# Graph attention on one core: key one-hots of four chunks by one comparison, nine gather places where there were six, and the row split moved to VectorE

## The chip, the cores and the metric

The kernel runs on one core of a Trainium2 chip. The time is the device time of one launch in microseconds (us), the median of several runs. The engines are TensorE (PE in the rows, its weight loads PEld), VectorE (DVE), ScalarE (ACT), GpSimd (POOL) and SyncE (SP, which here only issues DMAs).

## The reference

A graph of 3125 nodes and 103125 edges (sorted by destination) goes through four residual blocks, each `x = layernorm(x + block(x))`. The first three blocks (SAGE, a gated unit, GCN) use a dense adjacency matrix that the kernel builds first. The fourth block is what the change touches: three graph attention layers.

```
def _gat_conv(h_in, src, dst, eattr, W, a_src, a_dst, We, a_e, b, n_nodes):
    h = h_in @ W
    alpha = (h @ a_src)[src] + (h @ a_dst)[dst] + eattr @ We @ a_e
    alpha = leaky_relu(alpha, 0.2)
    m = segment_max(alpha, dst)
    ea = exp(alpha - m[dst])
    coef = ea / segment_sum(ea, dst)[dst]
    return segment_sum(h[src] * coef[:, None], dst) + b
skip = x
```

The three layers go from 128 to 80, 80 and 128 features with a relu between; the last adds `skip`, the block's own input.

## The kernel before

The edges stand in 816 chunks of 128 (one edge per partition), four chunks to a quad, 204 quads. Because edges are sorted by destination, a chunk's destinations lie in a window of 8 columns (WIN), and a quad's in 20 (REG). A layer has three stages.

**Pick.** For each edge the source's attention term is fetched. SyncE broadcasts a piece of the edges' low source bits (`e_lo`, 384 KB each, four places), VectorE compares it with the partition number (`one_hot`, L1379), TensorE multiplies (L1659), VectorE masks and reduces (L1386, L1390): 68 rounds. Beside it ScalarE scales the node rows (L1594), and they are split into three bf16 parts for a table in DRAM, `h_tab`: the leading part by ScalarE (L1597), the rest by GpSimd (L1315), the middle part by ScalarE (L1599), the last by GpSimd (L1317), then a store (L1601). GpSimd next issues 25 scatter DMAs of the destination terms (L1321), clears `gat_acc` (L1325), waits for the scatters, and begins to gather.

**Soft-max.** Scans and elementwise work on VectorE over 128x816, with three small DMAs through DRAM that turn the layout.

**Sum.** 144 of the quads are "tabled", 60 are "gathered" in 30 pairs. Each super-group is six runs of 4 tabled quads, with a pair between runs. For a tabled quad, VectorE makes `sum_key_hot` (a one-hot over 25 high source values times 8 window places, 200 keys, for each of the four chunks: L1476) and `sum_lo_coef` (one-hot of the low source bits times the coefficient, two f16 parts: L1466); eight matmuls (four chunks, two parts) of 200 columns build a table in PSUM (L1740), ScalarE copies it (L1633), and per batch of 12 quads TensorE contracts the tables with the nodes (50 fp32 matmuls of 240 columns, L1703), spread over the next batch after its first two quads. VectorE adds each quad's 20 columns to `gat_acc` (L1501). For a pair, GpSimd gathers the 8 chunks' rows of `h_tab` by 8 indirect DMAs (L1335) into a ring of `SLOTS` = 6 places of one pair each; VectorE makes two small tiles (L1484, L1490), TensorE does 24 short matmuls (L1722), VectorE adds four windows (L1515).

The orders are written by hand. On VectorE, quad c's turn makes the key and coefficient tiles of quad c+2; both rings have 3 places, so VectorE cannot run more than that ahead of TensorE. GpSimd's gathers of pair p wait for pair p-6's matmuls. On TensorE the pair's matmuls stand in the same queue as the quads', so a pair whose rows have not landed holds all that is behind it.

The adjacency stage at the start of the kernel builds its tables in the same manner, but its key tile is already made by one comparison of 800 elements (L358), with the four chunks innermost (`[KEYS, 4]`); its matmuls are L449.

Of the kernel before, what the change touches and what calls it, by code (L numbers as in the profile page):

```python
# [5 lines left out]
P = 128  # L6
# [49 lines left out]
SLOTS = 6  # L56
# [83 lines left out]
def gnn_kernel(nc, t, out):  # L140
# [771 lines left out]
    with ExitStack() as stack:  # L912
# [4 lines left out]
        with nc.Block() as block:  # L917
# [25 lines left out]
            def _(pool):  # L943
# [8 lines left out]
            def _(dve):  # L952
# [4 lines left out]
                last.then_inc(wxx_zeroed, 1)  # L957
                dve.wait_ge(loaded, 16 * loads)
# [65 lines left out]
    hi_hot = gb("hi_hot", [P, CH, NT], U8)  # L1024
# [191 lines left out]
    for l, (din, _) in enumerate(LAYERS):  # L1216
# [30 lines left out]
        with ExitStack() as stack, nc.Block() as block:  # L1247
# [15 lines left out]
            key_hot = kb("sum_key_hot", [P, SUM_KEY_RING, 4, KEYS], BF16)  # L1263
# [16 lines left out]
            def _(sp):  # L1280
                sp.dma_start(place[:], d_place).then_inc(landed, 16)
                sp.dma_start(row_f[:], d_row).then_inc(landed, 16)
                with sp.Fori(0, TIMES) as i:
                    for k in range(4):
# [3 lines left out]
                                     .partition_broadcast(P)).then_inc(pick_landed[k], 16)  # L1288
                passes = sp.value_load(passes_i[0:1, 0:1], min_val=1, max_val=passes_most)
                with sp.Fori(0, passes) as s:  # L1290
# [6 lines left out]
                    for made, most in ((key_made, 4 * TABLED), (parts_made, 2 * TABLED), (built, TABLED),  # L1297
# [14 lines left out]
            def _(pool):  # L1312
                nc.gpsimd.memset(row_parts[:, :, ROW - 1:ROW], 0.0)
                pool.wait_ge(leading_made, 1)
                nc.gpsimd.tensor_tensor(row_rest, nodes[:], part_of_row(0), ALU.subtract).then_inc(rest_made, 1)  # L1315
                pool.wait_ge(middle_made, 1)
                nc.gpsimd.tensor_tensor(part_of_row(2), row_rest, part_of_row(1), ALU.subtract  # L1317
                                        ).then_inc(parts_split, 1)
# [7 lines left out]
                pool.wait_ge(scattered, 16 * NT)  # L1326
# [578 lines left out]
```

## Time and profile before

| what | us |
|---|---|
| median of 3 runs (2471.44 to 2477.62) | 2476.71 |
| the profiled execution | 2470.59 |
| its span | 2468.9 |
| busy: PE, DVE, POOL | 1790.2, 1705.2, 925.6 |

The profile was taken on one further execution. Busy shares are averages over all stages. A line number names the instruction's line in the listing above; "idle before" in a row is the time the engine did nothing before it, with what ended it. The three layers' blocks begin at about 965, 1462 and 1942 us.

### The profile page before, as it was taken

What the parts mean: (1) busy time and instruction counts of PE and PEld (TensorE: products, weight loads), DVE (VectorE), ACT (ScalarE), POOL (GpSimd) and SP (SyncE); (2) the same over time, 40 slices, a digit from 0 to 9 for tenths busy, and PEclk for the clock granted to TensorE, in tenths of its full rate; (3) what the DMA queues carried; (4) which work ended last, traced back from release to release, by engine and by line L of the source; (5) the groups of instructions that cost most, each with busy time, mean ns of one, the idle gap of its engine ahead of it and who ended that gap; (6) DMA issues with size and microseconds to landing.
All of it is one profiled execution on the core that took longest, in us unless ns stands there. A gap on an engine that the chain in (4) does not pass through costs nothing. (4 is left out here: it accounts for less than half of the span.)

```text
span 2468.9 us, 50956 instructions
## 1 busy us (share of the span) xinstructions
PE 1790.2 (73%) x18592; PEld 1305.5 (53%) x18592; DVE 1705.2 (69%) x5447; ACT 526.4 (21%) x920; POOL 925.6 (37%) x859
## 2 busy tenths in 40 slices
PE   3777689588748429563899875739998665699886
PEld 1333444243324228562777755627776555477765
DVE  7999711511251564688999848889998478899874
ACT  6444300211130100101333220013332200233221
POOL 2000000000010000571877727727777276477760
PEclk9999999798869855555999975569999755699987
DMA  1333300000000022683444418924443287244430
GB/s 73 112 112 115 125 1 1 0 1 0 1 0 0 7 98 69 194 273 101 114 117 115 116 50 219 287 65 116 116 116 103 72 250 233 72 120 116 112 84 27
DMA packets 130428, 241.03 MB, mean 98 GB/s; under 512 B 35487, under 2 KB 47950, under 8 KB 129358
## 3 DMA queue, kind: packets, MB, share of 16 engines
q1 hardware_dynamic: 85758, 173.53, 22.6%
q0 software_dynamic: 25440, 45.06, 7.6%
q10 hardware_dynamic: 19056, 20.23, 2.8%
q8 instruction: 95, 1.56, 0.3%
q14 instruction: 79, 0.65, 0.1%
HBM read 201.91 MB, written 36.82 MB: 97 GB/s over the span
## 5 line engine op out<-in xcount | busy, mean ns | idle before, releaser
L1335 POOL DMA_INDIRECT sum_ring<-h_tab,gather_row x720 | 783.5, 1088 | 373.8 <-issue 237.0
L1740 PE MATMUL psum<-sum_key_hot,sum_lo_coef 128*128 128x200 bf16 x3456 | 398.0, 265 | 63.2 <-issue 40.2
L1703 PE MATMUL psum<-sum_table,nodes 128*81 128x240 f32 x1800 | 424.3, 370 | 0.0
L1740 PEld LDWEIGHTS psum<-sum_key_hot,sum_lo_coef 128*128 128x128 f16 x3456 | 333.1, 116 | 123.0 <-DVE sum_key_hot L1476 55.7
L1633 ACT ACTIVATE sum_table<-psum 128x500 f32<-128x500 f32 x432 | 253.6, 587 | 604.1 <-PE psum L1740 598.4
L1476 DVE TENSOR_SCALAR sum_key_hot<-iota_key,scan_b 128x200 bf16<-128x200 bf16 x1728 | 362.9, 279 | 27.5 <-PE psum L1740 26.1
L1659 PE MATMUL psum<-as_parts,sum_table 128*128 128x25 bf16 x7344 | 231.5, 183 | 153.1 <-DVE sum_table L1379 152.4
L1466 DVE TENSOR_TENSOR sum_lo_coef<-sum_lo_hot,coef 128x512 f16<-128x512 f16 x864 | 322.3, 412 | 0.1
L1659 PEld LDWEIGHTS psum<-as_parts,sum_table 128*128 128x128 bf16 x7344 | 211.9, 104 | 173.0 <-issue 172.9
L1703 PEld LDWEIGHTS psum<-sum_table,nodes 128*81 128x81 f32 x1800 | 253.9, 153 | 60.4
L475 PE MATMUL psum<-adj,parts 128*128 128x512 bf16 (+1 forms) x1225 | 249.8, 360 | 0.0
L449 PE MATMUL psum<-adj_key_hot,adj_lo_hot 128*128 128x200 bf16 x816 | 183.5, 372 | 70.0 <-DVE adj_key_hot L358 70.0
L475 PEld LDWEIGHTS psum<-adj,parts 128*128 128x128 f16 (+1 forms) x1225 | 111.2, 100 | 154.1 <-issue 43.8
L1379 DVE TENSOR_SCALAR sum_table<-sum_table,part_id 128x1536 bf16<-128x1536 bf16 x204 | 155.0, 760 | 36.2 <-DMA sum_table<-e_lo 35.3
L449 PEld LDWEIGHTS psum<-adj_key_hot,adj_lo_hot 128*128 128x128 f16 x816 | 88.7, 133 | 164.6 <-DVE adj_key_hot L358 148.0
L538 POOL TENSOR_TENSOR adj<-adj,ident_bf 128x128 bf16<-128x128 bf16 (+1 forms) x25 | 8.9, 394 | 399.8 <-SPq L513 399.8
L423 ACT CAST adj_counts<-psum 128x500 bf16<-128x500 f32 x204 | 117.4, 575 | 130.8 <-PE psum L449 130.8
L738 DVE TENSOR_TENSOR temp<-psum,temp 128x512 f32<-128x512 f32 (+1 forms) x21 | 13.1, 625 | 165.0 <-PE psum L475 160.6
L358 DVE TENSOR_TENSOR adj_key_hot<-iota_rep,adj_key 128x800 bf16<-128x800 bf16 x204 | 115.9, 568 | 0.0
L1390 DVE TENSOR_REDUCE as_cl<-score 128x300 f32 (+1 forms) x204 | 95.1, 466 | 25.4
L1722 PEld LDWEIGHTS psum<-sum_pick_coef,sum_ring 128*128 128x128 bf16 (+1 forms) x2160 | 79.5, 109 | 51.9 <-issue 41.9
L1722 PE MATMUL psum<-sum_pick_coef,sum_ring 128*128 128x16 f16 (+1 forms) x2160 | 80.3, 176 | 35.5 <-issue 35.5
(325 smaller groups left out, 1745.0 us busy)
## 6 DMA issues: line engine op xcount, KB each, us to landing
sum_table<-e_lo SPq DMA_DIRECT2D x204, 384.0 KB
sum_lo_hot<-d_lo SPq DMA_DIRECT2D x216, 256.0 KB
d_lo<-adj_lo_hot SPq DMA_DIRECT2D x102, 256.0 KB
sum_ring<-h_tab,gather_row POOLq DMA_INDIRECT x720
attr<-in_attr ACTq DMA_DIRECT2D x6, 1088.0 KB
h_tab<-sum_table ACTq DMA_DIRECT2D x3, 1525.0 KB
xT<-in_xT ACTq DMA_DIRECT2D x1, 1562.5 KB, 7.6
temp<-in_x SPq DMA_DIRECT2D x6, 256.0 KB, 5.6
```

What stands on the lines that cost most here:

```text
L423: nc.scalar.copy(counts[:, q % COUNT_RING, :], psum[:, q % COUNT_BANKS, 0:NT * REG]).then_inc(copied, 1)
L449: last = nc.tensor.matmul(to[:, :, at:at + WIN], lhsT=lo_hot[:, q % LO_RING, :, k], rhs=key_hot[:, q % KEY_RING, :, k].rearrange("p (h w) ...
L475: last = nc.tensor.matmul(psum[:, b % 2, 0:n], lhsT=table[:, s, h, :], rhs=adj[:, h, LEFT + lo:LEFT + lo + n], start=j == 0, stop=j == len ...
L1335: nc.gpsimd.indirect_dma_start(out=ring[:, p % SLOTS, k, :], out_offset=None, in_=h_tab, in_offset=bass.IndirectOffsetOnAxis(ap=at, axis=0 ...
L1379: nc.vector.tensor_scalar(lo_T[:, k % 2, :], lo_rep[:, k % 4, :], part_id[:], None, ALU.is_equal).then_inc(lo_used, 1)
L1466: nc.vector.tensor_tensor(lo_coef[:, c % COEF_RING, part], lo_hot[:, c // 2 % LO_GROUPS, c % 2], coef[:, part, None, 4 * q:4 * q + 4].to_b ...
L1476: nc.vector.tensor_scalar(key_hot[:, c % SUM_KEY_RING, k], iota_key[:], key[:, 4 * q + k:4 * q + k + 1], None, ALU.is_equal).then_inc(key_ ...
L1633: nc.scalar.activation(table[:, b % 2, :, c % BATCH, :], psum[:, c % SUM_BANKS, 0:NT * REG].rearrange("p (h w) -> p h w", w=REG), ACT.Copy ...
L1659: last = nc.tensor.matmul(psum[:, PICK_BANK + k % 2, c * NT:(c + 1) * NT], lhsT=lo_T[:, k % 2, c * P:(c + 1) * P], rhs=as_parts[:, part, : ...
L1703: last = nc.tensor.matmul(psum[0:WIDE + 1, OUT_BANK + b % 2, 0:BATCH * REG], lhsT=nodes[:, h, 0:WIDE + 1], rhs=table[:, b % 2, h].rearrang ...
L1722: last = nc.tensor.matmul(to[:, :, at:at + WIN], lhsT=ring[:, p % SLOTS, 4 * i + k, part * (WIDE + 1):part * (WIDE + 1) + wide], rhs=pick_ ...
L1740: last = nc.tensor.matmul(to[:, :, at:at + WIN], lhsT=lo_coef[:, c % COEF_RING, part, :, k], rhs=key_hot[:, c % SUM_KEY_RING, k].rearrange ...
```

## The change

Three edits, and what they need.

1. The key tile of a quad is made by one `tensor_tensor` of 800 elements in place of four `tensor_scalar` of 200. The tile's layout is now `[KEYS // 2, 4, 2]`: two neighbouring keys of chunk 0, the same two of chunk 1, and so on. TensorE reads a chunk's 200 keys as 100 pairs of bf16 that stand 16 bytes apart, where before they were contiguous. The constant `iota_quad` is made once; the keys are written twice each, as bf16, into the storage of `self_s` (`key_twice`, 1632 elements, once a layer).
2. The ring has nine places. Three lie in `xT`, which only the first layer's start and the last sum read; so `x` is stored to DRAM at the start of the attention block (1.6 MB, first in SyncE's queue) and loaded back in the last layer into the storage of `hi_hot`, after the picks. GpSimd no longer waits for the scatters before the gathers, but after them.
3. The two subtractions of the row split go from GpSimd to VectorE: one ahead of the first `one_hot`, the other behind it.

```diff
-SLOTS = 6
+SLOTS = 9
+OWN_SLOTS = 6
...
     iota_place = sb("iota_place", [P, WIN])
+    iota_quad = sb("iota_quad", [P, KEYS // 2, 4, 2], BF16)
+    hi_flat = sb("hi_hot", [P, CH * NT], U8)
+    hi_hot = hi_flat[:].rearrange("p (c h) -> p c h", h=NT)
+    x_last = hi_flat[:].bitcast(F32)[:, 0:NP]
...
             def _(sp):
+                sp.dma_start(d_xT, xT[:]).then_inc(x_kept, 16)
...
+                dve.wait_ge(iota_made, 1)
+                nc.vector.tensor_copy(iota_quad[:], iota_key[:].rearrange("p (n t) -> p n t", t=2)[:, :, None, :]
+                                      .to_broadcast([P, KEYS // 2, 4, 2]))
...
+            key_twice = self_s[:].bitcast(BF16).rearrange("p (c t) -> p c t", t=2)
...
-            ring = kb("sum_ring", [P, SLOTS, 4 * GATHERED, ROW], BF16)
+            own_ring = kb("sum_ring", [P, OWN_SLOTS, 4 * GATHERED, ROW], BF16)
+            x_ring = xT[:].bitcast(BF16)[:, 0:(SLOTS - OWN_SLOTS) * 4 * GATHERED * ROW].rearrange(
+                "p (s c e) -> p s c e", c=4 * GATHERED, e=ROW)
...
-            key_hot = kb("sum_key_hot", [P, SUM_KEY_RING, 4, KEYS], BF16)
+            key_hot = kb("sum_key_hot", [P, SUM_KEY_RING, KEYS // 2, 4, 2], BF16)
...
+                if l == len(LAYERS) - 1:
+                    sp.wait_ge(as_moved, 1)
+                    sp.dma_start(x_last, d_xT).then_inc(x_back, 16)
...
-                nc.gpsimd.memset(row_parts[:, :, ROW - 1:ROW], 0.0)
-                pool.wait_ge(leading_made, 1)
-                nc.gpsimd.tensor_tensor(row_rest, nodes[:], part_of_row(0), ALU.subtract).then_inc(rest_made, 1)
-                pool.wait_ge(middle_made, 1)
-                nc.gpsimd.tensor_tensor(part_of_row(2), row_rest, part_of_row(1), ALU.subtract
-                                        ).then_inc(parts_split, 1)
+                nc.gpsimd.memset(row_parts[:, :, ROW - 1:ROW], 0.0).then_inc(parts_split, 1)
                 pool.wait_ge(asad_made, 1)
...
-                pool.wait_ge(scattered, 16 * NT)
+                pool.wait_ge(x_kept, 16)
                 pool.wait_ge(rows_stored, 16)
...
+                    pool.wait_ge(scattered, 16 * NT)
                     nc.gpsimd.dma_reset()
...
+                dve.wait_ge(leading_made, 1)
+                nc.vector.tensor_tensor(row_rest, nodes[:], part_of_row(0), ALU.subtract).then_inc(rest_made, 1)
                 dve.wait_ge(pick_landed[0], 16)
                 one_hot(0)
+                dve.wait_ge(middle_made, 1)
+                nc.vector.tensor_tensor(part_of_row(2), row_rest, part_of_row(1), ALU.subtract
+                                        ).then_inc(parts_split, 1)
...
-                    for k in range(4):
-                        nc.vector.tensor_scalar(key_hot[:, c % SUM_KEY_RING, k], iota_key[:],
-                                                key[:, 4 * q + k:4 * q + k + 1], None, ALU.is_equal
-                                                ).then_inc(key_made, 1)
+                    nc.vector.tensor_tensor(
+                        key_hot[:, c % SUM_KEY_RING], iota_quad[:],
+                        key_twice[:, None, 4 * q:4 * q + 4, :].to_broadcast([P, KEYS // 2, 4, 2]), ALU.is_equal
+                        ).then_inc(key_made, 1)
...
-                    after(nc.vector.tensor_scalar(key[:], key[:], -1.0, None, ALU.add), 4)
+                    after(nc.vector.tensor_scalar(key_twice, key[:, :, None].to_broadcast([P, CH, 2]), -1.0, None,
+                                                  ALU.add), 4)
...
-                                    rhs=key_hot[:, c % SUM_KEY_RING, k].rearrange("p (h w) -> p h w", w=WIN),
+                                    rhs=key_hot[:, c % SUM_KEY_RING, :, k, :].rearrange(
+                                        "p (h w) t -> p h w t", w=WIN // 2),
```

VectorE's queue in the sum stage, before the change: two quads' turns (the number of elements stands after the names; "waits" names the semaphores).

```order
L1476 TENSOR_SCALAR sum_key_hot<-iota_key,scan_b 128x200 [waits sum0_built]
L1476 TENSOR_SCALAR sum_key_hot<-iota_key,scan_b 128x200 x3
L1466 TENSOR_TENSOR sum_lo_coef<-sum_lo_hot,coef 128x512 [waits sum0_built,sum0_lo_landed2]
L1466 TENSOR_TENSOR sum_lo_coef<-sum_lo_hot,coef 128x512
L1476 TENSOR_SCALAR sum_key_hot<-iota_key,scan_b 128x200 [waits sum0_built]
L1476 TENSOR_SCALAR sum_key_hot<-iota_key,scan_b 128x200 x3
```

The same place in the changed kernel (its line numbers are higher by some 20):

```order
L1496 TENSOR_TENSOR sum_key_hot<-iota_quad,self_s 128x800 [waits sum0_built]
L1487 TENSOR_TENSOR sum_lo_coef<-sum_lo_hot,coef 128x512 [waits sum0_built,sum0_lo_landed2]
L1487 TENSOR_TENSOR sum_lo_coef<-sum_lo_hot,coef 128x512
L1496 TENSOR_TENSOR sum_key_hot<-iota_quad,self_s 128x800 [waits sum0_built]
L1487 TENSOR_TENSOR sum_lo_coef<-sum_lo_hot,coef 128x512 [waits sum0_built,sum0_lo_landed2]
```

Four instructions of a quad have become one; the rest of the turn is as it was.

GpSimd's queue at the start of a layer, before (`sum_table` is the storage in which the row parts lie):

```order
L1313 MEMSET sum_table 128x25
L1315 TENSOR_TENSOR sum_table<-nodes,sum_table 128x2025 [waits gat0_leading_made]
L1317 TENSOR_TENSOR sum_table<-sum_table 128x25x81 [waits gat0_middle_made]
L1321 DMA e_first<-asad,first_pos 104576x1 [waits adj_zeroed]
L1321 DMA e_first<-asad,first_pos 104576x1 x24
L1325 MEMSET gat_acc 81x3328 [waits adj_iotas]
...
L1335 DMA sum_ring<-h_tab,gather_row 128x244 x48
L1335 DMA sum_ring<-h_tab,gather_row 128x244 [waits sum0_pair_built]
```

And now:

```order
L1334 MEMSET sum_table 128x25
L1337 DMA e_first<-asad,first_pos 104576x1 [waits adj_zeroed]
L1337 DMA e_first<-asad,first_pos 104576x1 x24
L1341 MEMSET gat_acc 81x3328 [waits adj_iotas]
...
L1351 DMA sum_ring<-h_tab,gather_row 128x244 x48
L1351 DMA xT<-h_tab,gather_row 128x244 x24
L1351 DMA sum_ring<-h_tab,gather_row 128x244 [waits sum0_pair_built]
```

The scatters follow the small memset directly, and 72 gathers (48 and 24) stand ahead of the first one that waits for a pair's matmuls, where 48 did.

VectorE's queue where the picks begin, in the changed kernel (before it, the rows at L1411 and L1415 were not there):

```order
L1389 TENSOR_TENSOR as_parts<-as_rest,as_parts 128x25 [waits gat0_chain]
L1411 TENSOR_TENSOR sum_table<-nodes,sum_table 128x2025 [waits gat0_leading_made]
L1396 TENSOR_SCALAR sum_table<-sum_table,part_id 128x1536 [waits adj_lo_stored1]
L1415 TENSOR_TENSOR sum_table<-sum_table 128x25x81 [waits gat0_middle_made]
```

Both new rows wait for ScalarE, and the rounds of picks are behind them.

## Rows read from the trace of the kernel before

**Rows 1.** Busy time by window, the first layer's sum stage: PE, PEld, DVE, ACT, POOL, clock
```profile
1220.00:1280.00 60.00, 55.10 (x545) 45.81 (x543) 54.91 (x260) 18.20 (x31) 46.29 (x46) 1.00 0.44 116
```

**Rows 2.** Timeline, a stretch of the sum stage: start us, us, engine, line, op
```profile
1306.70 0.82 DVE L1476 TENSOR_SCALAR sum_key_hot<-iota_key,scan_b 128x200 bf16<-128x200 bf16 x4
...
1306.80 0.89 PE L1740 MATMUL psum<-sum_key_hot,sum_lo_coef 128*128 128x200 bf16 x8 [0.64 <-issue]
...
1307.44 0.75 DVE L1466 TENSOR_TENSOR sum_lo_coef<-sum_lo_hot,coef 128x512 f16<-128x512 f16 x2
...
1307.53 0.97 PE L1703 MATMUL psum<-sum_table,nodes 128*81 128x240 f32 x4
...
1308.19 0.80 DVE L1476 TENSOR_SCALAR sum_key_hot<-iota_key,scan_b 128x200 bf16<-128x200 bf16 x4
...
1309.06 1.38 PE L1703 MATMUL psum<-sum_table,nodes 128*81 128x240 f32 x6
```

**Rows 3.** Timeline, what a pair puts into VectorE's queue: its first row, the next quad's
```profile
1303.17 0.21 DVE L1484 TENSOR_TENSOR sum_pick_hot<-sum_place,iota_place 128x64 bf16<-128x64 f32 x1
...
1305.13 0.17 DVE L1501 TENSOR_TENSOR gat_acc<-gat_acc,psum 81x20 f32 x1
```

**Rows 4.** TensorE's lines in the first layer: ns min/median/max, first and last start
```profile
L1740 PE MATMUL psum<-sum_key_hot,sum_lo_coef x1152: 246/249/435, 1164.0 to 1444.4; 128*128 128x200 bf16 x192
L1703 PE MATMUL psum<-sum_table,nodes x600: 366/366/607, 1190.0 to 1455.7; 128*81 128x240 f32 x150
L1722 PE MATMUL psum<-sum_pick_coef,sum_ring x720: 169/171/219, 1170.0 to 1438.7; 128*128 128x16 f16 x120, 128*81 128x16 f16 x60
```

**Rows 5.** The adjacency stage: a window (clock behind the counts), its matmuls' durations, timeline
```profile
100.00:150.00 50.00, 38.43 (x172) 18.64 (x172) 49.78 (x129) 24.45 (x43) 0.00 (x0) 1.00 0.31 114
...
L449 PE MATMUL psum<-adj_key_hot,adj_lo_hot x816: 352/368/399, 38.0 to 277.1; 128*128 128x200 bf16 x164
...
155.86 0.56 DVE L358 TENSOR_TENSOR adj_key_hot<-iota_rep,adj_key 128x800 bf16<-128x800 bf16 x1
...
156.34 0.40 DVE L406 TENSOR_TENSOR adj<-adj,adj_counts 128x500 bf16 x1
...
156.48 0.90 PE L449 MATMUL psum<-adj_key_hot,adj_lo_hot 128*128 128x200 bf16 x4 [0.25 <-DVE adj_key_hot L358]
```

**Rows 6.** GpSimd's timeline, first layer: gather 1, 49 and the last, 240
```profile
1057.79 0.98 POOL L1335 DMA_INDIRECT sum_ring<-h_tab,gather_row  x1 [6.68 <-issue]
...
1171.14 0.94 POOL L1335 DMA_INDIRECT sum_ring<-h_tab,gather_row  x1 [47.26 <-PE psum L1722]
...
1435.33 0.94 POOL L1335 DMA_INDIRECT sum_ring<-h_tab,gather_row  x1 [0.30 <-issue]
```

**Rows 7.** TensorE's timeline, the last pair but two of the first layer
```profile
1417.01 0.87 PE L1722 MATMUL psum<-sum_pick_coef,sum_ring 128*128 128x16 f16 x24 [2.59 <-issue]
```

**Rows 8.** Timeline where the second layer's picks begin
```profile
1480.48 1.91 ACT L1597 CAST sum_table<-nodes 128x2025 bf16<-128x2025 f32 x1
...
1482.47 3.90 POOL L1315 TENSOR_TENSOR sum_table<-nodes,sum_table 128x2025 f32<-128x2025 f32 x1 [19.97 <-ACT sum_table L1597]
1482.58 4.21 DVE L1379 TENSOR_SCALAR sum_table<-sum_table,part_id 128x1536 bf16<-128x1536 bf16 x1
...
1489.19 3.49 DVE L1379 TENSOR_SCALAR sum_table<-sum_table,part_id 128x1536 bf16<-128x1536 bf16 x1
```

**Rows 9.** Groups by shape: a VectorE fp32 subtraction's kin, mean ns
```profile
L584 DVE TENSOR_TENSOR xT<-xT,temp 128x512 f32<-128x512 f32 x18 | 12.5, 692 | 0.6
```

**Rows 10.** Timeline: a pick held by the DMAs; a score's landing; the coefficients' coming
```profile
1503.16 0.62 DVE L1379 TENSOR_SCALAR sum_table<-sum_table,part_id 128x1536 bf16<-128x1536 bf16 x1 [4.77 <-DMA sum_table<-e_lo]
...
1133.71 1.01 DVE L1429 TENSOR_TENSOR score<-score,scan_b 128x816 f32<-128x816 f32 x1 [1.11 <-DMA score<-e_as]
...
1161.94 0.43 DVE L1553 TENSOR_SCALAR coef<-as_cl 128x512 f16<-128x512 f32 x1 [1.95 <-ACT as_cl L1621]
```

**Rows 11.** DMA issues: a transfer of x, KB, us to landing
```profile
xT<-in_xT ACTq DMA_DIRECT2D x1, 1562.5 KB, 7.6
```

More of the change, by code:

```diff
@@ L171, in gnn_kernel @@
     h_tab = dram("h_tab", [NP, ROW], BF16)
+    d_xT = dram("d_xT", [P, NP])
     xT = sb("xT", [P, NP])
@@ L921, in gnn_kernel @@
             lo_ready = sem("lo_ready")
+            iota_made = sem("iota_made")
             lo_stored = sem("lo_stored")
@@ L1023, in gnn_kernel @@
     loop_share = gb("loop_share", [P, CH])
-    hi_hot = gb("hi_hot", [P, CH, NT], U8)
     link_rows = gb("link_rows", [1, 4, P])
@@ L1257, in gnn_kernel, with ring @@
             row_pair = kb("sum_row_pair", [1, GATHERED * PAIRS], I32)
-            ring = kb("sum_ring", [P, SLOTS, 4 * GATHERED, ROW], BF16)
+            own_ring = kb("sum_ring", [P, OWN_SLOTS, 4 * GATHERED, ROW], BF16)
+            x_ring = xT[:].bitcast(BF16)[:, 0:(SLOTS - OWN_SLOTS) * 4 * GATHERED * ROW].rearrange(
+                "p (s c e) -> p s c e", c=4 * GATHERED, e=ROW)
+            def ring(slot):
+                return own_ring[:, slot] if slot < OWN_SLOTS else x_ring[:, slot - OWN_SLOTS]
             pick_hot = kb("sum_pick_hot", [P, 2, 4 * GATHERED, WIN], BF16)
@@ L1296, in _ @@
                     sp.wait_ge(pass_done, 4)
-                    for made, most in ((key_made, 4 * TABLED), (parts_made, 2 * TABLED), (built, TABLED),
+                    for made, most in ((key_made, TABLED), (parts_made, 2 * TABLED), (built, TABLED),
                                        (copied, TABLED), (contracted, BATCHES), (added, ADDS), (prepared, 14),
@@ L1335, in _ @@
                             nc.gpsimd.indirect_dma_start(
-                                out=ring[:, p % SLOTS, k, :], out_offset=None, in_=h_tab,
+                                out=ring(p % SLOTS)[:, k, :], out_offset=None, in_=h_tab,
                                 in_offset=bass.IndirectOffsetOnAxis(ap=at, axis=0)
@@ L1599, in _ @@
                 nc.scalar.copy(part_of_row(1), row_rest).then_inc(middle_made, 1)
-                act.wait_ge(parts_split, 1)
+                act.wait_ge(parts_split, 2)
                 act.dma_start(h_tab.rearrange("(t p) c -> p t c", p=P), row_parts).then_inc(rows_stored, 16)
@@ L1723, in gathered_sums @@
                                     to[:, :, at:at + WIN],
-                                    lhsT=ring[:, p % SLOTS, 4 * i + k, part * (WIDE + 1):part * (WIDE + 1) + wide],
+                                    lhsT=ring(p % SLOTS)[:, 4 * i + k, part * (WIDE + 1):part * (WIDE + 1) + wide],
                                     rhs=pick_coef[:, p % 2, :, 4 * i + k, :],
@@ L1731, in _ @@
                         b, j = c // BATCH, c % BATCH
-                        pe.wait_ge(key_made, 4 * c + 4)
+                        pe.wait_ge(key_made, c + 1)
                         pe.wait_ge(parts_made, 2 * c + 2)
@@ L1740, in _ @@
                                 last = nc.tensor.matmul(
-                                    to[:, :, at:at + WIN], lhsT=lo_coef[:, c % COEF_RING, part, :, k],
-                                    rhs=key_hot[:, c % SUM_KEY_RING, k].rearrange("p (h w) -> p h w", w=WIN),
+                                    to[:, :, at:at + WIN].rearrange("p h (w t) -> p h w t", t=2),
+                                    lhsT=lo_coef[:, c % COEF_RING, part, :, k],
+                                    rhs=key_hot[:, c % SUM_KEY_RING, :, k, :].rearrange(
+                                        "p (h w) t -> p h w t", w=WIN // 2),
                                     start=k == 0 and part == 0, stop=k == 3 and part == 1, skip_group_check=True)
@@ L1779, in _ @@
             pe.wait_ge(twice_made, 1)
+            pe.wait_ge(x_back, 16)
             for i, (k0, k1) in enumerate(FOURS):
@@ L1786, in _ @@
                                      rhs=w_last[:], start=True, stop=True)
-                    last = nc.tensor.matmul(psum[:, 3 + i % 3, at:at + P], lhsT=xT[:, k * P:(k + 1) * P],
+                    last = nc.tensor.matmul(psum[:, 3 + i % 3, at:at + P], lhsT=x_last[:, k * P:(k + 1) * P],
                                             rhs=twice[:], start=True, stop=True)
```

3 lines of the change are left out of this document (2 added, 1 removed).

## The prediction

> **What bounds the kernel now.** I read the slices of the page first: only the last three fifths of the span, the three attention layers, hold the edited lines. Then the busy time by window inside one layer's sum stage [rows 1]: of 60 us TensorE is busy 55.1, VectorE 54.9, and GpSimd 46.3 in 46 gathers; its timeline has 0.30 us between two gathers [rows 6], and 46.3 + 46 x 0.30 = 60.1, so GpSimd is never idle. Three engines at 92% or more: only the pace of each tells which is first. I work it out per batch of 12 quads (2.5 pairs) from the timeline.
>
> VectorE: a quad's turn takes 1308.19 - 1306.70 = 1.49 us, of which the four key comparisons take 1307.44 - 1306.70 = 0.74 [rows 2]; what a pair adds takes 1305.13 - 1303.17 = 1.96 us [rows 3]. A batch: 12 x 1.49 + 2.5 x 1.96 = 22.8 us.
>
> TensorE: eight matmuls of 200 columns take 0.89 us, one alone 0.249 [rows 2, 4], so they start (0.89 - 0.249) / 7 = 0.092 us apart. Six contractions take 1.38 us, one 0.366, so 0.203 apart. A pair's 24 take 0.87 - 0.17 = 0.70 [rows 4, 7]. A batch: 96 x 0.092 + 50 x 0.203 + 2.5 x 0.72 = 20.8 us.
>
> GpSimd: 192 gathers from 1171.14 to 1436.3 are 1.38 us each [rows 6], 20 to a batch: 27.6 us. It is the slowest, but six pairs are in the ring when the stage starts. The lead lasts until near the end: toward the end pairs hold TensorE, one of them for 2.59 us [rows 7].
>
> Measured: from 1164.0 to the end of the last contraction at 1456.0 [rows 4] the stage takes 292 us: 26 up to the first contraction (batch 0 and two quads), 10.3 for the last batch's contractions, and between them some 23.3 us a batch. So VectorE sets the pace (22.8), and GpSimd adds a wait at the end.
>
> **Keys by one comparison.** The sum stage does not show 800 elements compared at once, but the adjacency stage does, with the same tiles' sizes: the next instruction starts 156.34 - 155.86 = 0.48 us behind L358 [rows 5]. The key part of a turn falls from 0.74 to 0.48. Bounds: 0.48 and the 0.56 of the row's own length. A batch on VectorE becomes 22.8 - 12 x 0.26 = 19.7 us (20.6 at the upper bound). VectorE is then ahead of TensorE's 20.8.
> The Trainium skill, VectorE: DVE Perf Modes, in its tier table, has the scalar comparison of bf16 at four elements a cycle and the two-tensor one at two. By that alone the edit loses: 800 elements stream in 208 ns as four scalar comparisons and in 417 ns as one, an estimate of 0.2 us a quad. The rows count the whole instruction, and there one beats four.
>
> **How TensorE reads the pairs** is the open price, and it decides the sign. The sum stage reads contiguous keys at 0.092 us per 200 columns. The adjacency stage reads the same number with single bf16 values 8 bytes apart, at the same granted clock of 1.00 (2.4 GHz) [rows 1, 5]: 0.90 us for four, 0.352 for one, (0.90 - 0.352) / 3 = 0.183 apart [rows 5], twice as long. New are pairs of neighbouring bf16 values, 16 bytes from pair to pair. Bounds: 0.092 and 0.183. I take 0.092. The contraction moves 240 fp32 columns in 0.203 us, 4.7 bytes a ns; contiguous bf16 moves 400 bytes in 92 ns, 4.3 bytes a ns; and the single values 8 bytes apart are one word of 4 bytes per 0.92 ns, 4.4. All three fit one word of 4 bytes at a time, and a pair fills one. Against it: counted in stretches of 16 bytes, both strided layouts touch 100 of them per 200 columns, and then the pairs would be as slow as the singles.
> The Trainium skill, SBUF — State Buffer, in the note on cachelines under Door 1: The DMA port swizzle, says that two hits on a 16-byte line are enough for full rate. By it both strided layouts are free; the row of the adjacency stage has two values in each 16 bytes and takes 0.183, so the trace contradicts it, and it lends the pairs no support.
>
> **Nine places.** 72 gathers are issued ahead of the stage, where 48 were, so 168 are left: 168 x 1.38 = 232 us from 1171.1, the end at 1403 and 1405 landed. TensorE wants the last pair near quad 139: batch 0 to 1186, then (139 - 12) / 12 x 21.2 = 224, 1410. It no longer waits, by 5 us. With the old six places, 192 x 1.38 would end at 1436 and the quicker VectorE would gain almost nothing; edits 1 and 2 live by each other. The 72 fit: the scatters start where the row split started or before, so the gathers begin some 21 us before 1057.8 (the split's place, and the 6.68 us wait for the scatters, are gone [rows 6, 8]), and 72 x 1.38 = 99 us end by 1136, while the stage starts at 1164.
>
> **The sum stage after.** Batch 0 stays with VectorE: 24.6 - 12 x 0.26 = 21.5. Eleven batches at TensorE's 20.8, with 2% for its first two quads of each batch, where it wants a quad each 0.74 us and lives on the ring of three: 21.2 x 11 = 233. The tail 10.3. Together 265 against 292: **27 us a layer**, 22 if VectorE's key part takes 0.56, 31 with no loss at all. The other layers run the same code. Three layers: -81; I take 26 each, **-78** (-60 to -93).
>
> **The row split on VectorE.** Before, GpSimd's two subtractions held one comparison of VectorE to 4.21 and another to 3.49 us [rows 8], where it takes 0.62 [rows 10]: 6.5 us lost. Now VectorE does them: 512 fp32 elements take 0.692 [rows 9], so 2025 take about 0.69 + 1513 / 0.96 GHz, taken from the row's own slope as 2.3 to 2.7, twice: 4.6 at least. It also waits: for ScalarE's cast until 1482.4, then for the second cast of 1.9 us, of which the first comparison hides 0.6. The rounds begin at about 1489.1 with one comparison made, and the fourth pick ends near 1495.3; before, near 1493.7. **+1.6 in layers 2 and 3, +0.2 in layer 1**, whose second comparison is late anyway: +3.5. Behind the waiting instruction stand all 68 rounds. If VectorE's waits cost nothing the edit gains 2 a layer; if the casts come late it costs 4.
> The stall of 4.77 us [rows 10], where a round's broadcast waits behind the store of `h_tab`, stays; it only moves. Gathers beside the broadcasts for some 20 us longer take 0 to 2 us a layer: +3.
>
> **The small ones.** `key_twice` writes 1632 elements from fp32, about 1.8 us where 0.58 stood; two keys instead of eight give back 0.5; VectorE waits 1.95 us there for the coefficients [rows 10]: 0, and 0.7 a layer if that wait were gone. The store of x, 1.6 MB, stands ahead of the attention block's loads in SyncE's queue; it takes 7.6 us to land elsewhere [rows 11], and the loads take longer to issue than that: +1 (0.4 to 5). The load of x in the last layer starts beside the small DMAs of the score, for which VectorE already waits 1.11 us [rows 10]: +4 (0 to 8). `iota_quad` is made while the loads land: 0.
>
> **Sum**: -78 + 3.5 + 3 + 1 + 4 = -66.5. The profiled execution took 2470.6, which gives 2404; the median of the runs shown is 6.1 above it. **I predict 2408 us**, 2.8% faster than the median before.
>
> **Rivals.**
> B, the gathers still bind. GpSimd's pace has only 5 us of room: from 1.41 us per gather on it sets the end. At 1.50 (more descriptors at once, or slower landing) the last pair is there at 1171 + 252 + 2 = 1425, 18 us of work follow, and a layer takes 279: -39 + 11.5, so 2449. For it: the mean of 1.38 with its gap stands well above the 0.94 + 0.30 of the rows, so some gathers are held up already. Against it: nothing in the edits lengthens one.
> C, the pairs cost a part. Each ns per matmul costs 96 x 11 x 3 = 3.2 us; 21 ns more (0.113) eat the whole gain: 2475.
> D, slower. The pairs are read like the singles, 0.183. TensorE's batch becomes 20.8 + 96 x 0.091 = 29.5, above GpSimd's and VectorE's. A layer: 22 + 325 + 10.3 = 357, +65; three layers +196, with the rest +207: **2684**. It decides from 0.113 us on. For it: the count of 16-byte stretches.
> E, the change does less than it says: the comparison of 800 runs at its slow form, as the page's rates would have it, 0.95 in place of 0.74. Then a batch takes 25.3: +28 + 2.5 a layer, with the rest +103, 2580. The row at 0.48, for the same count and operand kinds, leaves it 1 in 100.
>
> **Chances.** Forecast 0.67, B 0.11, C 0.06, D 0.15, E 0.01. About 0.3% (7 us) is what a measurement here can tell from none. Faster by more: forecast and B, 0.78; within: C, 0.06; slower: D and E, 0.16. The forecast's own range is 2380 to 2436. The range for 8 in 10 reaches over B and C and leaves out D, E and the tails: 2378 to 2478.
>
> **What the changed profile would show.** L1740's successor with eight matmuls in 0.89 us, not 1.6: this row alone parts D from the rest. The key comparison near 0.56 long. TensorE busy nearly without gaps from batch 1 on, at some 21 us a batch. No waits ahead of the last pairs' matmuls; if they stand there, B. The 72nd gather done before the stage starts. Two VectorE subtractions of 2.3 us, and no comparison of 3 us but one beside the clearing of `gat_acc`. What would make it wrong: the reading rate first, then a pick stage longer by more than 5 us a layer.

## The result and the profile after

| kernel | median us | runs |
|---|---|---|
| before | 2474.44 | 2471.44 to 2477.62 |
| changed | 2667.33 | 2665.09 to 2668.0 |

Four runs of each; three of those of the kernel before were known ahead of the prediction. The ratio is 1.0778, with a 95% interval of 1.0759 to 1.0796: the change makes the kernel 7.8% slower, where 2.8% faster was forecast. The time is near that of rival D, 2684.

The page, busy time by engine, and the groups of the two lines of the key edit (busy us, mean ns | idle before and its cause):

```profile
PE 2053.4 (77%) x18592; PEld 1399.1 (52%) x18592; DVE 1614.3 (61%) x4158; ACT 527.2 (20%) x920; POOL 948.4 (36%) x853
...
L1762 PE MATMUL psum<-sum_key_hot,sum_lo_coef 128*128 128x200 bf16 x3456 | 679.4, 359 | 8.2 <-DVE sum_lo_coef L1487 8.2
```

TensorE has 263 us more work and the same number of instructions. One matmul of 200 columns is 359 ns long where 249 was the median [rows 4], nearly the 352 to 368 of the adjacency stage's [rows 5]. The window of the first layer that answers to [rows 1]:

```profile
1220.00:1280.00 60.00, 60.00 (x422) 42.48 (x421) 38.76 (x131) 14.73 (x26) 47.20 (x43) 1.00 0.38 97
```

TensorE is busy in all of the 60 us, at the same granted clock of 1.00, and gets through 422 matmuls where it did 545. VectorE fell from 54.91 to 38.76 us, as it now waits for TensorE. The timeline has the rate (start us, us, engine, line, op):

```profile
1189.37 3.96 PE L1762 MATMUL psum<-sum_key_hot,sum_lo_coef 128*128 128x200 bf16 x21
...
1191.02 0.58 DVE L1496 TENSOR_TENSOR sum_key_hot<-iota_quad,self_s 128x800 bf16<-128x800 bf16 x1
...
1191.51 0.75 DVE L1487 TENSOR_TENSOR sum_lo_coef<-sum_lo_hot,coef 128x512 f16<-128x512 f16 x2
```

21 matmuls in 3.96 us with one at 0.36: (3.96 - 0.36) / 20 = 0.180 us apart, against 0.092 before. The comparison's successor starts 0.49 us behind it, as the forecast had it. TensorE's lines in the first layer, which answer to [rows 4], with the same columns:

```profile
L1762 PE MATMUL psum<-sum_key_hot,sum_lo_coef x1152: 338/360/417, 1169.1 to 1509.7; 128*128 128x200 bf16 x192
...
L1725 PE MATMUL psum<-sum_table,nodes x600: 363/365/386, 1193.7 to 1521.0; 128*81 128x240 f32 x150
```

The stage takes 1521.4 - 1169.1 = 352 us where it took 292; the other two layers 352 also. Three stages were 292, 293 and 300 before, so they account for +172 of the span's +197.4. The rest lies between the stages: +5 before the first, +5 before the second, +15 before the third. VectorE's timeline shows where half of the last 15 come from, the score of the last layer (idle before in brackets),

```profile
2234.60 1.01 DVE L1450 TENSOR_TENSOR score<-score,scan_b 128x816 f32<-128x816 f32 x1 [8.84 <-DMA score<-e_as]
```

for which it had waited 1.22 us in that layer before the change. The split of the rows, here in the second layer, is in each of them:

```profile
1548.66 2.27 DVE L1411 TENSOR_TENSOR sum_table<-nodes,sum_table 128x2025 f32<-128x2025 f32 x1 [6.64 <-ACT sum_table L1619]
1550.84 0.61 DVE L1396 TENSOR_SCALAR sum_table<-sum_table,part_id 128x1536 bf16<-128x1536 bf16 x1
1552.88 2.27 DVE L1415 TENSOR_TENSOR sum_table<-sum_table 128x2025 bf16<-128x2025 f32 x1 [1.42 <-ACT sum_table L1621]
```

GpSimd's timeline, gathers 1, 72 and 73, answers to [rows 6]:

```profile
1039.57 1.11 POOL L1351 DMA_INDIRECT sum_ring<-h_tab,gather_row  x1 [0.16 <-issue]
...
1140.95 1.72 POOL L1351 DMA_INDIRECT xT<-h_tab,gather_row  x1 [0.30 <-issue]
1176.75 1.71 POOL L1351 DMA_INDIRECT sum_ring<-h_tab,gather_row  x1 [34.08 <-PE psum L1744]
```

The gathers start 18 us earlier, and 72 are done 26 us ahead of the stage. No pair's matmuls wait any more, but with a stage of 352 us that says little.

### The profile page after: what moved, and what is told of

Its sections match the earlier page's. It is cut to its first block and busy times, and to the rows that moved or that the text cites. A ratio compares the mean times of both kernels' runs of the same rounds, so it can differ in the third digit from the quotient of the medians.

```text
span 2666.3 us, 49679 instructions
## 1 busy us (share of the span) xinstructions
PE 2053.4 (77%) x18592; PEld 1399.1 (52%) x18592; DVE 1614.3 (61%) x4158; ACT 527.2 (20%) x920; POOL 948.4 (36%) x853
## 5 line engine op out<-in xcount | busy, mean ns | idle before, releaser
L1762 PE MATMUL psum<-sum_key_hot,sum_lo_coef 128*128 128x200 bf16 x3456 | 679.4, 359 | 8.2 <-DVE sum_lo_coef L1487 8.2
L1351 POOL DMA_INDIRECT sum_ring<-h_tab,gather_row x504 | 585.5, 1162 | 273.0 <-issue 152.3
L1762 PEld LDWEIGHTS psum<-sum_key_hot,sum_lo_coef 128*128 128x128 f16 x3456 | 395.6, 116 | 215.6 <-issue 7.1
L1496 DVE TENSOR_TENSOR sum_key_hot<-iota_quad,self_s 128x800 bf16<-128x800 bf16 x432 | 246.2, 571 | 278.8 <-PE psum L1762 278.4
L1725 PEld LDWEIGHTS psum<-sum_table,nodes 128*81 128x81 f32 x1800 | 281.8, 157 | 85.0
L1351 POOL DMA_INDIRECT xT<-h_tab,gather_row x216 | 243.9, 1129 | 65.8 <-issue 65.8
L1396 DVE TENSOR_SCALAR sum_table<-sum_table,part_id 128x1536 bf16<-128x1536 bf16 x204 | 137.7, 675 | 29.9 <-DMA sum_table<-e_lo 28.4
L1337 POOL DMA_INDIRECT e_first<-asad,first_pos x75 | 86.4, 1151 | 80.1 <-DVEq L1385 58.2
```

What stands on the lines that cost most here:

```text
L1351: nc.gpsimd.indirect_dma_start(out=ring(p % SLOTS)[:, k, :], out_offset=None, in_=h_tab, in_offset=bass.IndirectOffsetOnAxis(ap=at, axis=0 ...
L1396: nc.vector.tensor_scalar(lo_T[:, k % 2, :], lo_rep[:, k % 4, :], part_id[:], None, ALU.is_equal).then_inc(lo_used, 1)
L1496: nc.vector.tensor_tensor(key_hot[:, c % SUM_KEY_RING], iota_quad[:], key_twice[:, None, 4 * q:4 * q + 4, :].to_broadcast([P, KEYS // 2, 4 ...
L1725: last = nc.tensor.matmul(psum[0:WIDE + 1, OUT_BANK + b % 2, 0:BATCH * REG], lhsT=nodes[:, h, 0:WIDE + 1], rhs=table[:, b % 2, h].rearrang ...
L1762: last = nc.tensor.matmul(to[:, :, at:at + WIN].rearrange("p h (w t) -> p h w t", t=2), lhsT=lo_coef[:, c % COEF_RING, part, :, k], rhs=ke ...
```

## The experiments

Two questions: what TensorE pays for in a strided read, and whether the forecast of 2408 would have held if the read were free. Twelve kernels. Ratios are to the kernel before, run on the same chip.

### Four ways to read the same tile

Only what L1762 reads differs, and with it the grouping in which its result is written (the read in one stretch, in runs of four, runs of eight, and single keys two apart). The columns read are not the chunk's own, so these four kernels serve for their times alone:

```diff
-  rhs=key_hot[:, c % SUM_KEY_RING, :, k, :].rearrange("p (h w) t -> p h w t", w=WIN // 2)
+  rhs=flat[:, k * KEYS:(k + 1) * KEYS].rearrange("p (h w t) -> p h w t", w=WIN // 2, t=2)                   # read_row
+  rhs=flat.rearrange("p (h w k t) -> p h w k t", w=WIN // 4, k=4, t=4)[:, :, :, k, :]                       # read_fours
+  rhs=flat.rearrange("p (h k t) -> p h k t", k=4, t=WIN)[:, :, k, :]                                        # read_eights
+  rhs=flat.rearrange("p (b h w k) -> p b h w k", b=2, w=WIN, k=2)[:, k // 2, :, :, k % 2]                   # read_singles_4b
```

`flat` is the quad's 800 elements in one row.

> The changed kernel, but TensorE reads each chunk's 200 columns as one stretch of the tile that the one comparison wrote (elements 200k to 200k+199), so the columns are not the chunk's own and the sums are not the reference's; everything else, the number and size of every instruction too, is the changed kernel's. If the strided read is what cost the 3 x 87 us, a matmul goes back to 0.092 us, a batch to about 20.8 us, the sum stage to about 265 us, and the run to 2406 (1611 us outside the three sum stages of the changed kernel and 3 x 265), range 2400 to 2425. If the time went into something else that came with the edit (the matmul writes PSUM by runs of two here too, and VectorE's comparison writes 800 elements at once), the matmuls stay at 0.18 us and the run near 2667.

> The same, but a matmul reads runs of four keys (8 bytes, one run every 32 bytes) from the same 800 elements; the columns are again not the chunk's own. Lines theory (a matmul pays for each 16-byte line that its read touches, 100 lines in pairs and in singles, 50 here, 25 in one stretch, and no less than 0.092 us): 50 lines are covered by the 0.092 us, the run comes to 2406. Span theory (it pays for the bytes between its first and last column, 1600 in pairs and here): 0.18 us, 2667. Any-gap theory (whatever is not one stretch is read at half rate): 0.18 us, 2667. Run theory (runs of at least 8 bytes are read at the full rate): 2406. I hold the lines theory at 0.5, the run theory at 0.25.

> The same with runs of eight keys (16 bytes every 64 bytes, 25 lines). Lines theory and run theory (at 8 or at 16 bytes): 0.092 us a matmul, 2406. Span theory and any-gap theory: 0.18 us, 2667. If fours are slow and eights fast, it takes a whole 16-byte line.

> The same with single keys 4 bytes apart (as if chunks were interleaved two by two, 2 bytes in every 4, 800 bytes from first to last column, 50 lines). Lines theory: 0.092 us, 2406. Span theory: 0.092 us, 2406. Run theory and any-gap theory: 0.18 us, 2667.

| read | columns in 16 bytes | lines per matmul | us per matmul | median us | ratio |
|---|---|---|---|---|---|
| pairs, 16 bytes apart (the change) | 2 | 100 | 0.180 | 2667.33 | 1.0778 |
| one stretch | 8 | 25 | 0.092 | 2543.89 | 1.026 [1.0245, 1.028] |
| runs of four | 4 | 50 | 0.096 | 2543.47 | 1.025 [1.0222, 1.0273] |
| runs of eight | 8 | 25 | 0.091 | 2551.22 | 1.028 [1.0258, 1.0305] |
| singles, 4 bytes apart | 4 | 50 | 0.095 | 2540.28 | 1.024 [1.0224, 1.0259] |

(The fifth column's values are from groups of eight in each timeline, 0.89 to 0.92 us less one of 0.25, over seven; the stretch's is the median's and the group's.) The theory of lines holds: both layouts with 50 lines are within 5% of the free read. Span falls (runs of four span as much as pairs), so do "any gap" (all three have gaps) and "runs of 8 bytes" (singles 4 bytes apart are not slow). The account by which I chose, one word of 4 bytes at a time, falls too: a pair fills a word and still costs 0.180. So do lines of another size: the pairs and the runs of four both touch 50 stretches of 32 bytes, and the pairs and the singles 4 bytes apart both touch 100 of 8 bytes, yet one of each two is twice as slow.

But every expectation of the total missed: 2540 to 2551 in place of 2406. Something else took 134 to 145 us, in all four alike. The kernel with one stretch, its groups:

```profile
L1744 PE MATMUL psum<-sum_pick_coef,sum_ring 128*128 128x16 f16 x1008 | 55.1, 171 | 77.2 <-issue 77.2
...
L1744 PE MATMUL psum<-sum_pick_coef,xT 128*128 128x16 f16 x432 | 23.7, 171 | 35.0 <-issue 35.0
```

Ahead of the pairs' matmuls TensorE waits 112 us, where it was 35.5 before the change and 0 in the changed kernel: rival B, and worse than B had it. Why, is in the timeline of VectorE and GpSimd in the kernel with one stretch. First GpSimd:

```profile
1257.88 3.56 POOL L1351 DMA_INDIRECT sum_ring<-h_tab,gather_row  x1 [0.30 <-issue]
1261.74 0.94 POOL L1351 DMA_INDIRECT sum_ring<-h_tab,gather_row  x1 [0.30 <-issue]
```

and VectorE at that time:

```profile
1258.00 0.57 DVE L1496 TENSOR_TENSOR sum_key_hot<-iota_quad,self_s 128x800 bf16<-128x800 bf16 x1
1258.49 0.76 DVE L1487 TENSOR_TENSOR sum_lo_coef<-sum_lo_hot,coef 128x512 f16<-128x512 f16 x2
1259.16 0.17 DVE L1522 TENSOR_TENSOR gat_acc<-gat_acc,psum 81x20 f32 x1
1259.24 0.57 DVE L1496 TENSOR_TENSOR sum_key_hot<-iota_quad,self_s 128x800 bf16<-128x800 bf16 x1
1259.73 0.76 DVE L1487 TENSOR_TENSOR sum_lo_coef<-sum_lo_hot,coef 128x512 f16<-128x512 f16 x2
1260.40 0.22 DVE L1505 TENSOR_TENSOR sum_pick_hot<-sum_place,iota_place 128x64 bf16<-128x64 f32 x1
1260.65 0.29 DVE L1511 TENSOR_TENSOR sum_pick_coef<-sum_pick_hot,coef 128x128 f16<-128x128 bf16 x1
1261.34 0.91 DVE L1536 SCALAR_TENSOR_TENSOR gat_acc<-psum,gat_acc 81x20 f32 x4 [0.39 <-issue]
```

A gather that takes 0.94 us elsewhere takes 3.56 here. VectorE's instructions, all of them `tensor_tensor`, follow each other without a pause from 1255.43 to 1260.62; then come 0.03 us of pause, L1511, and 0.39 us more. The gather ends at 1261.44, 0.82 us behind the start of the short pause. The other long ones end in the same way: of the 504 gathers in this kernel's three sum stages 46 take over 3 us, up to 4.95, and each of them ends 0.73 to 0.82 us behind the start of the first pause of VectorE that falls into it. A gather can end without one: 82 of the 504 do, all within 2.1 us, and `read_fours` and `fours` have six of 3.4 us each that do.

Before the change VectorE did not pause more often: 40 times in the window of [rows 1], where this kernel has 52. It ran from 1244.98 to 1257.37, 12.4 us, without any, and the eight gathers that lie wholly in that stretch took 0.94 to 1.28 us. One of them, with VectorE beside it:

```profile
1250.27 0.74 DVE L1466 TENSOR_TENSOR sum_lo_coef<-sum_lo_hot,coef 128x512 f16<-128x512 f16 x2
1250.70 1.22 POOL L1335 DMA_INDIRECT sum_ring<-h_tab,gather_row  x1 [0.30 <-issue]
1250.94 0.16 DVE L1501 TENSOR_TENSOR gat_acc<-gat_acc,psum 81x20 f32 x1
1251.02 0.93 DVE L1476 TENSOR_SCALAR sum_key_hot<-iota_key,scan_b 128x200 bf16<-128x200 bf16 x4
```

In its sum stages 367 of 576 gathers saw no pause, and 364 of these took less than 1.4 us. What edit 1 took away is not the pauses but the `tensor_scalar` comparisons, among which gathers mostly pass.

The Trainium skill, SBUF — State Buffer, section Who interferes with whom, has it that a VectorE instruction with two inputs in SBUF contends with a GpSimd instruction that reads SBUF. A gather reads its row numbers from `gather_row` there, and the rows above agree in that the gather is held, 3.56 us against 0.94; that it is this reading which is held, no run here shows. The same section has one instruction as the length of a hold; here a gather is held over nine.

### Is it the one comparison, and does a pause help?

`old_keys` undoes edit 1 alone. `fours` makes edit 1 right with runs of four:

```diff
-key_hot = kb("sum_key_hot", [P, SUM_KEY_RING, KEYS // 2, 4, 2], BF16)
+key_hot = kb("sum_key_hot", [P, SUM_KEY_RING, KEYS // 4, 4, 4], BF16)
-key_twice = self_s[:].bitcast(BF16).rearrange("p (c t) -> p c t", t=2)
+key_fours = [of[:].bitcast(BF16).rearrange("p (c t) -> p c t", t=4) for of in (self_s, scan_f)]
...
-"p (h w) t -> p h w t", w=WIN // 2
+"p (h w) t -> p h w t", w=WIN // 4
```

`fours_drain` and `fours_small` add one line each to its loop over the quads:

```diff
 key_hot_of(c + AHEAD_KEYS)
+dve.wait_ge(key_made, c + AHEAD_KEYS + 1)                                      # fours_drain
+nc.vector.tensor_scalar(spare[:, c], iota_key[:, 0:2], 1.0, None, ALU.add)     # fours_small
 coef_of(c + AHEAD_KEYS)
```

> The changed kernel with edit 1 undone (four tensor_scalar comparisons into a tile with each chunk's keys contiguous); nine places and the split on VectorE stay. VectorE sets the pace again at 22.8 us a batch, and a gather passes between the short comparisons as before, 1.38 us each. What edits 2 and 3 cost by the changed kernel's trace is there: 2.6 us in the setup, 3 to 5 a layer in the picks, 8 more in the last layer where the load of x delays the score: about 20. What they give is the end of the sum stage without waiting for gathers, about 5 a layer. Both theories (lines for TensorE, lock-out for GpSimd): 2480, range 2466 to 2490. If it stays near 2545, the gathers suffer from something in edits 2 or 3 and not from the one comparison.

> The whole change with a layout in runs of four keys ([KEYS // 4, 4, 4], each key stored four times), so that the columns that TensorE reads are the right ones and touch 50 lines of 16 bytes. Lines theory: 0.092 us a matmul. Lock-out theory (VectorE's two-input 16-bit instructions follow each other without a pause, and a gather of GpSimd ends only at VectorE's next pause, 3.5 us and more later): gathers of 3.5 and 4.7 us, matmuls of pairs that wait, 2546 as with the four kernels that read freely, plus 1 us a layer for the keys' second copy: 2545 to 2555. If the price was only in columns that were not the chunk's own: nothing changes by that, data has no say.

> As the kernel with runs of four, but in each turn VectorE waits until its key comparison has ended before it starts the coefficient tile, a pause of about 0.06 to 0.1 us a quad. Lock-out theory: one pause a quad lets a gather through each turn, gathers near 1.4 us, no waits ahead of the pairs' matmuls, VectorE 19.7 + 12 x 0.1 = 20.9 a batch, about 266 us a layer, 2410, range 2400 to 2440. If gathers need a longer pause (the ones seen were 0.2 to 0.46 us) it stays at 2550. If the gathers were slowed by the DMA traffic of a denser TensorE and VectorE and not by VectorE's instructions, it stays at 2550 too.

> As the kernel with runs of four, but with an extra tensor_scalar of two elements per turn between the key comparison and the coefficient tile (its result is used by nobody), some 0.06 us. If a one-input instruction between two-input ones is enough to let GpSimd in: about 2410. If GpSimd needs VectorE to be idle for a while, or the instruction is too short to matter: 2550.

(Own places are the six in `sum_ring`; the mean was 1088 ns before the change.)

| kernel | median us | ratio | mean of a gather, ns (own places) |
|---|---|---|---|
| old_keys | 2454.43 | 0.9946 [0.9928, 0.9964] | 1121 |
| fours | 2537.48 | 1.0283 [1.0251, 1.0314] | 1306 |
| fours_drain | 2413.75 | 0.9777 [0.9747, 0.9807] | 1050 |
| fours_small | 2541.47 | 1.0311 [1.0278, 1.0344] | 1266 |

`fours` came out 8 us below its range, and `old_keys` 12: for the latter I had taken 5 us a layer as the gain of the places, and it was more (below). That `old_keys` is fast again, with edits 2 and 3 in it, puts the held gathers down to the one comparison; 7 of its 504 gathers still took over 3 us, where `fours` has 48 of 504. `fours_drain` came as the lock-out theory says, and `fours_small` took the time of `fours`. One wait a quad is worth 124 us. VectorE's timeline in `fours_drain`:

```profile
1258.05 0.56 DVE L1497 TENSOR_TENSOR sum_key_hot<-iota_quad,self_s 128x800 bf16<-128x800 bf16 x1
...
1258.65 0.76 DVE L1487 TENSOR_TENSOR sum_lo_coef<-sum_lo_hot,coef 128x512 f16<-128x512 f16 x2
```

The comparison ends at 1258.61, and the next instruction starts 0.04 us later, where without the wait it starts 0.07 before the end. GpSimd beside it:

```profile
1257.64 0.95 POOL L1351 DMA_INDIRECT xT<-h_tab,gather_row  x1 [0.30 <-issue]
1258.90 0.99 POOL L1351 DMA_INDIRECT xT<-h_tab,gather_row  x1 [0.30 <-issue]
1260.20 1.05 POOL L1351 DMA_INDIRECT xT<-h_tab,gather_row  x1 [0.30 <-issue]
```

The longest gather in its sum stages takes 1.35 us, and TensorE waits for no pair. In `fours_small` an instruction stands at the same place, but VectorE does not pause there:

```profile
1257.52 0.56 DVE L1498 TENSOR_TENSOR sum_key_hot<-iota_quad,self_s 128x800 bf16<-128x800 bf16 x1
1258.00 0.16 DVE L1596 TENSOR_SCALAR spare<-iota_key 128x2 bf16<-128x2 bf16 x1
1258.07 0.75 DVE L1488 TENSOR_TENSOR sum_lo_coef<-sum_lo_hot,coef 128x512 f16<-128x512 f16 x2
```

It gains nothing, and gathers of 3.76 and 4.96 us stay. So where nearly all is `tensor_tensor`, a moment between two instructions lets GpSimd in, and one `tensor_scalar` of two elements a quad does not. Four of 200 elements mostly do, with no moment between them. What it is in the four (their number, their length, or their single input against the two of a `tensor_tensor`) no run has parted, and it is not sure either: in `old_keys` one gather took 8.05 us, beside 24 such comparisons. No kernel here has four short `tensor_tensor` comparisons, which would part number from kind.

### What the other parts are worth

`one_a_line` reads one column of each 16 bytes. `six_places` is `fours_drain` with `SLOTS = 6`. `late_x` moves the load of x to ScalarE's queue just ahead of its loop of the sum stage. `split_back` is `late_x` with edit 3 undone:

```diff
+    rhs=flat.rearrange("p (h w e) -> p h w e", w=4, e=8)[:, :, None, :, k].to_broadcast([P, NT, 2, 4])   # one_a_line
...
-                    sp.dma_start(x_last, d_xT).then_inc(x_back, 16)
+                    act.dma_start(x_last, d_xT).then_inc(x_back, 16)      # late_x
```

> The changed kernel, but each matmul's 200 columns are one element from each of 100 stretches of 16 bytes, and each group of four stretches is read twice in turn: 200 changes of line for 200 columns (the columns are not the chunk's own, and the sums not the reference's). Lines theory, a price of 1.83 ns for each change of line: 200 of them, 0.366 us a matmul, a batch 96 x 0.366 + 10.2 + 1.8 = 47 us, a layer 22 + 11 x 47 + 10 = 550, the run near 1611 + 1650 = 3260. If the strided reads simply run at half rate whatever the stride: 0.183 us, 2667.

> The kernel with runs of four and the pause, with six ring places in the place of nine (the store and the load of x stay, though nothing needs them). 48 gathers stand ahead of the stage again, 192 are left; in the kernel with nine places a gather and its gap take 1.35 us: 1171 + 259 + 2 = 1432 for the last pair, where TensorE wants it near 1411, and 18 us behind it: 1450 in place of 1437, 13 us a layer, 2413.8 + 39 = 2453. If the places are worth nothing once the gathers pass freely: 2414.

> The kernel with runs of four and the pause, with the load of x in the last layer issued by ScalarE's queue just ahead of the sum stage, not by SyncE's behind the picks. In the changed kernel the score's DMA came 8.84 us late in the last layer, before the change 1.22, and the coefficients' copy 1.1 us later than before. If the load of x is the cause, the last layer gets 7 to 9 us back: 2413.8 - 8 = 2406. If the load is paid elsewhere (gathers or the loads of the low one-hots beside it) or the score is late for another reason: 2414.

> The same with the late load of x, and with the two subtractions of the row split back on GpSimd (edit 3 undone). In the changed kernel VectorE spends 2 x 2.27 us on them and waits 4.39 and 1.42 beside them; before, GpSimd's held two comparisons for 6.5 us. The prediction had the edit at +1.6 us in layers 2 and 3. If that holds, undoing it gives 3.5 us: 2406 - 3.5 = 2402. If the gathers, which then begin some 8 us later, come too late for the nine places to be full at the stage's start (they were done 32 us ahead of it), or the broadcasts suffer more: 2406 to 2415.

| kernel | median us | ratio |
|---|---|---|
| one_a_line (one run) | 3612.89 | |
| six_places | 2450.66 | 0.9915 [0.9889, 0.994] |
| late_x | 2405.28 | 0.9724 [0.9699, 0.9749] |
| split_back | 2398.05 | 0.9704 [0.9682, 0.9727] |

`one_a_line`, timeline and a window:

```profile
1302.95 3.17 PE L1762 MATMUL psum<-sum_key_hot,sum_lo_coef 128*128 128x200 bf16 x8
1305.94 2.58 PE L1725 MATMUL psum<-sum_table,nodes 128*81 128x240 f32 x6
...
1312.17 3.17 PE L1762 MATMUL psum<-sum_key_hot,sum_lo_coef 128*128 128x200 bf16 x8
1315.15 1.40 PE L1725 MATMUL psum<-sum_table,nodes 128*81 128x240 f32 x6
```

```profile
1200.00:1260.00 60.00, 60.00 (x229) 27.47 (x228) 19.51 (x54) 8.04 (x14) 26.87 (x28) 0.59 0.25 63
```

(3.17 - 0.556) / 7 = 0.373 us a matmul, 1.87 ns for each of 200 changes of line, where the theory said 0.366. The total was too low by 350 us all the same, as the granted clock fell to 0.59 in such windows (a mixture of the levels of 1.2 and 2.4 GHz), with TensorE never idle: six contractions take 1.40 us at one place and 2.58 at another, and a stage takes 668 us where 550 was expected.

`six_places` came 2 us from its expectation: with free gathers, places are worth 37 us. `late_x` gets 8.5 us back by the medians, with intervals of the ratios that touch; the score's wait in the last layer is 1.31 again, after 9.62 in `fours_drain`:

```profile
2063.37 1.01 DVE L1447 TENSOR_TENSOR score<-score,scan_b 128x816 f32<-128x816 f32 x1 [1.31 <-DMA score<-e_as]
```

`split_back` is the fastest kernel here, 3.0% under the kernel before. Its median is 7 us under `late_x`'s, with intervals that overlap; in the traces, one of each, the stretch between two sum stages is 3.2 and 4.5 us shorter. So edit 3 costs some 3 to 4 us a layer, as far as this shows.

## Why the prediction was wrong

**How TensorE reads the pairs** is the step that failed. It chose 0.092 us a matmul by an account in words of 4 bytes; the runs show 0.180 for pairs, 0.096 and 0.095 for four columns per 16 bytes, and 0.373 for one. That is a price per line of 16 bytes changed, 1.8 to 1.9 ns, covered by the 0.092 us of 200 columns up to some 50 lines. It made the sum stages 52 to 60 us longer each, where 26 less was forecast. The three rates that "fitted" a word at a time fit lines too: single values 8 bytes apart are 100 lines. The evidence against stood in the same paragraph and was given 0.15. Rival D's arithmetic was good: a stage of 357 us forecast, 352 measured; +207 forecast, +193 measured.

**Rival B, mis-sized.** Its chance was 0.11, and its argument against itself, "nothing in the edits lengthens one", was the second error, hidden in the changed kernel by the first. With the read free the kernel would still have lost: 2544, not 2408. GpSimd's pace was taken as a property of GpSimd; it depends on what VectorE runs beside it. The change to `tensor_tensor` made the mean gather in the sum stage 1.39 us long, where it was 1.09. Gathers of 3.7 and 4.0 us stand in the changed kernel's first two batches too, where VectorE does not yet wait for TensorE. B's arithmetic holds: 1.69 us from gather to gather, 168 of them from 1176.1, and its 2 and 18 us behind them give a stage of 311 us, and 310 to 311 were measured. Its point of decision, 1.41 us, lies between the 1.34 of `fours_drain`, where no pair waits, and this 1.69; nothing tests it closer.

**Keys by one comparison**: right, 0.49 from start to start where 0.48 was taken; a free turn of VectorE takes 1259.24 - 1258.00 = 1.24 us, forecast 1.23.

**The sum stage after**: with the read and the gathers free it takes 269 us in each layer (`fours_drain`), 265 to 266 forecast, and its wait costs VectorE about 0.1 us a quad. Three stages are 78 us shorter than before, exactly the -78 of the sum; all the rest came to +21 in the span where +11.5 was forecast, and so that kernel is at 2414 and not at 2408. (The sum itself gives 2410 with the 6.1 us that it names.)

**Nine places**: that TensorE then waits for no pair is right once the gathers pass. The stages took 295 us in the mean before; with both edits they take 269. "Edits 1 and 2 live by each other" holds for edit 1: with the one comparison in six places they take 284 (`six_places`), and the 11 us come with quicker gathers, 192 of them at 1.33 in place of 1.39 us from one to the next, while TensorE still waits 30 us for pairs. It does not hold for edit 2: with the places and without edit 1 they take 283 (`old_keys`), 12 us less, about what TensorE had waited for pairs (9.8, 11.1 and 14.6 us). The argument had looked at the first layer alone, where that is least.

**Row split**: sized at +1.6 in layers 2 and 3 and +0.2 in layer 1, it is some 3 to 4 us a layer. The subtractions' own 2.27 us were in the range; the first waits 6.64 us for ScalarE's cast in layer 2, and the first round is masked 7.9 us later there in `late_x` than in `split_back`, near the 8.1 (1.6 and 6.5) that the working implies. Mis-sized was what comes back: the rounds then take 5.2 us less in layer 2 and 2.8 in layer 3, where the two long comparisons were to give 6.5.

**The store and the load of x**: +1 and +4 forecast. The block begins 2.3 us later after the store (one run's trace); the load costs 7.6 us at the score, at the top of the range of 0 to 8, and 8.5 by the medians, which cannot tell the two apart. **`key_twice`**: 1.01 us, 1.8 forecast, no matter.

## What to carry to other kernels

Count the 16-byte lines that a matmul's moving operand changes, not its bytes: with 200 bf16 columns, four to a line cost 4% and two doubled the time, so interleave in runs of four or more. Where GpSimd gathers beside VectorE, look at what VectorE runs and whether it ever pauses, not at how busy it is: to put one long `tensor_tensor` for four short `tensor_scalar` held the gathers up, and one wait between two instructions, worth 124 us here, set them free. And when two of one's own figures rest on one account of the hardware, test that account against the layout one will use before weighing it.

## What was not expected of the hardware

- A gather can be held for 3.5 to 5 us while VectorE's `tensor_tensor` instructions follow each other without a gap, and a gap of 0.03 to 0.04 us frees it, some 0.8 us later.
- The price of a line is in time, not in TensorE's cycles: the two groups of eight shown for `one_a_line` both take 3.17 us, and the clock granted to them was 0.50 (1.2 GHz) and 1.00 (2.4 GHz), by their windows:

```profile
1302.90:1306.00 3.10, 3.10 (x10) 1.22 (x9) 1.24 (x7) 0.00 (x0) 2.49 (x3) 0.50 0.46 145
1312.10:1315.10 3.00, 3.00 (x10) 1.01 (x8) 0.78 (x4) 0.04 (x1) 0.00 (x0) 1.00 0.33 87
```

- Where TensorE waited for pairs, less clock was granted too. In the kernel that reads one stretch, two windows of the first layer, the first with 6.67 us of idle TensorE, were granted 0.83 and 1.00:

```profile
1320.00:1340.00 20.00, 13.33 (x123) 11.09 (x124) 10.20 (x37) 3.53 (x6) 15.73 (x15) 0.83 0.41 99
1340.00:1360.00 20.00, 19.29 (x187) 16.29 (x186) 15.05 (x48) 6.93 (x12) 15.73 (x15) 1.00 0.44 108
```
